# One block for two attentions and two feed-forwards, with stage ends laid into neighbouring stages

## The edit

- The four stages become one block with one set of eight banks; all loops are unrolled. The queue of each engine is written out as slots, and drains and weight work stand in slots of a neighbouring stage: the first attention's drain in the gated feed-forward's tiles 0 to 2, the gated feed-forward's drain in the second attention's tile 0, the second attention's drain in the plain feed-forward's tiles 0 to 2.
- The gated weights are cast by POOL to f32, turned by PE and copied by ACT in the first attention. The second attention's weights are turned and its first two tiles projected in the gated feed-forward. The plain weights' means, signs and turns stand in the second attention's tiles 1 to 6.
- In the gated feed-forward a tile's norm is spread over two further tiles, with two buffers for the centred tile; the high part of the hidden block and the affine of the norm go from DVE to ACT.
- Scores and maxima load 128 columns of weights instead of 82 (`qs_flat`, `ks_flat`, 46 columns of padding); the outputs' other rows are not read.
- The store of a tile is two transfers, of 80 and of 2 partitions.

```diff
-        qs = [[sb(f"qs{i}{h}", [P, H // 2, T], F16) for h in range(2)] for i in range(2)]
-        ks = [sb(f"ks{i}", [P, H // 2, T], F16) for i in range(2)]
+        PAD = P - SH
+        qs_flat = [[sb(f"qs{i}{h}", [P, H // 2 * T + PAD], F16) for h in range(2)] for i in range(2)]
+        ks_flat = [sb(f"ks{i}", [P, H // 2 * T + PAD], F16) for i in range(2)]
+        qs = [[q[:, 0:H // 2 * T].rearrange("p (n t) -> p n t", t=T) for q in pair] for pair in qs_flat]
+        ks = [k[:, 0:H // 2 * T].rearrange("p (n t) -> p n t", t=T) for k in ks_flat]
...
         class Norm:
+            def center_of(self, n):
+                return self.xc[(n + len(self.xc) - 1) % len(self.xc)]
...
-                    m = v.tensor_scalar(self.w["xn"][:, c, :], self.w["xn"][:, c, :], vec1[:, 1, c:c + 1], vec1[:, 2, c:c + 1],
-                                        ALU.mult, ALU.add)
+            def act_affine(self, a, n):
+                a.wait_ge(self.s["ln_x2"], n + 1)
+                for c in range(KD):
+                    m = a.activation(self.w["xn"][:, c, :], self.w["xn"][:, c, :], ACT.Identity, scale=vec1[:, 1, c:c + 1], bias=vec1[:, 2, c:c + 1])
                 m.then_inc(self.s["ln_xn"], 1)
...
-        attention(0)
-        feed_forward(0)
-        end_phase()
-        weights0.close()
-        raw_w1 = sb("raw_w1", [P, K1, D])
-        raw_w2 = sb("raw_w2", [P, KD, F1])
-        attention(1)
-        feed_forward(1)
+        end_phase()
+        bank = [ps(f"bank{i}", [P, 512]) for i in range(8)]
+        r1 = sb("r1", [P, 3 * KD * F0])
...
+        class Attention:
...
-                        for x in range(n):
-                            m = pe.matmul(maxb[u % 2][0:SH, x * S:(x + 1) * S],
-                                          qs[par][hh][0:KR, p0 + x, bb * S + qt * SH:bb * S + (qt + 1) * SH],
-                                          ks[par][0:KR, p0 + x, bb * S:(bb + 1) * S], start=True, stop=True)
+                for x in range(n):
+                    q0 = (p0 + x) * T + bb * S + qt * SH
+                    m = pe.matmul(self.maxb[u % 2][:, x * S:(x + 1) * S], qs_flat[par][hh][0:self.KR, q0:q0 + P],
+                                  ks[par][0:self.KR, p0 + x, bb * S:(bb + 1) * S], start=True, stop=True)
+                m.then_inc(s["mm"], 1)
...
-                        for kt in range(2):
-                            m = pe.matmul(expb[g % ER][0:SH, kt * S:(kt + 1) * S],
-                                          ks[par][0:KX, c * JJ + jj, bb * S + kt * SH:bb * S + (kt + 1) * SH],
-                                          qs[par][hh][0:KX, c * JJ + jj, bb * S:(bb + 1) * S], start=True, stop=True)
+                for kt in range(2):
+                    k0 = (c * JJ + jj) * T + bb * S + kt * SH
+                    m = pe.matmul(self.expb[g % self.ER][:, kt * S:(kt + 1) * S], ks_flat[par][0:self.KX, k0:k0 + P],
+                                  qs[par][hh][0:self.KX, c * JJ + jj, bb * S:(bb + 1) * S], start=True, stop=True)
+                m.then_inc(s["sc"], 1)
...
+            def when(self, i):
+                if self.first:
+                    return dict(QK=0, HIGH=23, VAL=7)
+                return dict(QK=1, HIGH=5, VAL=6) if i else dict(QK=20, HIGH=24, VAL=26)
...
+        class Gated:
+            M, UR, DN, HI, HD = K0, 2, 3, 6, 3
...
+            def pe_turn(self, pe, b):
+                claim(pe, 1, self.s["wt"], b + 1)
+                for n in range(4 * b, 4 * b + 4):
+                    w, r = divmod(n, KD * self.M)
+                    if w < 2:
+                        c, m = divmod(r, self.M)
+                        src = r1[:, (w * KD * self.M + m * KD + c) * P:(w * KD * self.M + m * KD + c + 1) * P]
+                    else:
+                        m, c = divmod(r, KD)
+                        src = r1[:, (w * KD * self.M + c * self.M + m) * P:(w * KD * self.M + c * self.M + m + 1) * P]
+                    pe.wait_ge(self.s["cast"], w + 1)
+                    mm = pe.transpose(bank[1][:, (n - 4 * b) * P:(n - 4 * b + 1) * P], src, ident[:, :])
+                mm.then_inc(self.s["turn"], 1)
+            def pe_slot(self, pe, i, m):
+                self.up(pe, i, m)
+                if self.M * i + m >= self.DN:
+                    self.down(pe, *divmod(self.M * i + m - self.DN, self.M))
+                if m == 0 and i >= 3:
+                    self.norm_back2(pe, i - 3)
+                if m == 1 and i >= 2:
+                    self.norm_var(pe, i - 2)
+                if m == 4 and i >= 1:
+                    self.norm_mean(pe, i - 1)
+                if m == 5 and i >= 2:
+                    self.norm_back(pe, i - 2)
+            def high(self, act, i, m):
+                s, n0 = self.s, self.M * i + m
+                act.wait_ge(s["hid"], n0 + 1)
+                if n0 >= self.HI:
+                    act.wait_ge(s["dn"], n0 - self.HI + 1)
+                act.activation(g_hh[:, m, :], g_hid[:, m % self.HD, :], ACT.Copy).then_inc(s["hh"], 1)
+            def act_slot(self, act, i, m):
+                self.silu(act, i, m)
+                if self.M * i + m >= 1:
+                    self.high(act, *divmod(self.M * i + m - 1, self.M))
+                if m == 1 and i >= 3:
+                    self.affine_hi(act, i - 3)
+                if m == 5 and i >= 1:
+                    self.ln.act_square(act, i - 1)
+            def dve_slot(self, v, i, m):
+                if m == 3 and i >= 1:
+                    self.update(v, i - 1)
+                self.hidden(v, i, m)
+                if m == 0 and i >= 3:
+                    self.ln.dve_scale2(v, i - 3)
+                if m == 1 and i >= 2:
+                    self.root_first(v, i - 2)
+                if m == 2 and i >= 2:
+                    self.ln.steps(v, i - 2, range(1, 2))
+                if m == 3 and i >= 2:
+                    self.root_last(v, i - 2)
+                if m == 4 and i >= 1:
+                    self.ln.dve_center(v, i - 1)
+                if m == 5 and i >= 2:
+                    self.ln.dve_scale(v, i - 2)
...
+        class Plain:
...
+            def dve_scales(self, v, w):
+                s = self.s
+                dst, src, n = ((alpha1, raw_w1, D), (alpha2, raw_w2, F1))[w]
+                v.wait_ge(s["w_in"], 32)
+                v.tensor_reduce(dst[:, :], src, AX.X, ALU.add, apply_absolute_value=True).then_inc(s["alpha"], 1)
+                v.wait_ge(s["alpha"], 2 * w + 1)
+                v.tensor_scalar(dst[:, :], dst[:, :], 1.0 / n, None, ALU.mult).then_inc(s["alpha"], 1)
+            def act_sign(self, act, j):
+                if j % 4 == 0:
+                    act.wait_ge(self.s["alpha"], j // 2 + 1)
+                part = r1[:, 512 * j:512 * j + 512]
+                act.activation(part, part, ACT.Sign).then_inc(self.s["sign"], 1)
+            def sp_out(self, sp, l):
+                s = self.s
+                rows = out.rearrange("b s d -> (b s) d")[l * T:(l + 1) * T, :].rearrange("(q p) d -> p q d", p=SH)
+                sp.wait_ge(s["ot"], 2 * l + 2)
+                sp.dma_start(rows[0:80], p_ot[0:80, :, :]).then_inc(s["out"], 16)
+                sp.dma_start(rows[80:SH], p_ot[80:SH, :, :]).then_inc(s["out"], 16)
...
+            @block.tensor
+            def _(pe):
...
+                for i in range(NT):
+                    for g in range(NS):
+                        att0.pe_step(pe, i, g)
+                        if 1 <= i <= 5 and g in (17, 29) and (i, g) != (5, 29):
+                            ffn0.pe_turn(pe, 2 * (i - 1) + g // 29)
+                att0.weighted_at(pe, LAST, NS)
+                for i in range(NT):
+                    for m in range(K0):
+                        ffn0.pe_slot(pe, i, m)
+                        if i == 0 and m == 0:
+                            att0.weighted_at(pe, LAST, NS + 2)
+                            att0.weighted_at(pe, LAST, NS + 4)
+                            att0.norm_back(pe, LAST - 1)
+                        if i == 0 and m in (3, 4):
+                            att0.project(pe, LAST, m - 3)
+                        if i == 1 and m == 0:
+                            att0.norm_mean(pe, LAST)
+                        if i == 1 and m == 2:
+                            att0.norm_var(pe, LAST)
+                        if i == 1 and m == 5:
+                            att0.norm_back(pe, LAST)
+                        if (i, m) in ((2, 2), (3, 2), (4, 2), (4, 3)):
+                            att1.turn_weights(pe, i - 2 + m - 2)
+                        if i == 5 and m in (1, 2, 3):
+                            for k in ((0,), (1, 2), (3,))[m - 1]:
+                                att1.qk(pe, 0, k)
+                        if (i, m) in ((5, 4), (6, 1)):
+                            for kt in range(2):
+                                att1.values(pe, 0, i - 5, kt)
+                        if i == 6 and m in (2, 3, 4):
+                            for k in ((0, 1), (2,), (3,))[m - 2]:
```

(131 more changed lines are left out.)

1946 lines of the change are left out of this document (1006 added, 940 removed).

## The computation

```python
h = L0_tok(x);  h = concatenate([h, txt], axis=1)            # (16, 164, 256)
h = h + L0_attn(layernorm(h))
h = h + L0_ffn(layernorm(h))      # (silu(x @ wg.T) * (x @ wu.T)) @ wd.T, int weights / 127, 768 hidden
h = h + L1_attn(layernorm(h))     # x + 0.1 * (softmax(clip(q @ k.T * scale)) @ v @ Wo.T + bo)
h = h + L1_ffn(layernorm(h))      # gelu(x @ bw1.T + b1) @ bw2.T + b2, bw = mean|w| * sign(w), 1024 hidden
```

## Baseline

| | before |
|---|---|
| median of 3 runs | 1073.24 us (1072.33 to 1078.49) |
| profiled execution: time, span | 1074.44 us, 1072.4 us |
| mean granted TensorE clock | 0.84 of full speed |
| busy share of the span | PE 75%, DVE 67%, ACT 44%, POOL 36% |
| first attention, 160 to 470 us: PE, DVE, ACT, POOL busy | 263.81, 209.42, 172.19, 120.83 us; clock 0.91 |
| plain feed-forward, 970 to 1058 us: the same | 78.88, 38.46, 47.04, 51.67 us; clock 1.00 |
| last stretch, 1058 to 1072 us: the same | 1.17, 0.60, 1.08, 0.00 us; clock 0.55; DMA 35 GB/s |
| DVE's affine of the gated feed-forward's norm (`ln_xn<-ln_xn,vec`), 16 times | 6.5 us in all |

### One profiled run, no edit

One profiled execution on the slowest core, in us unless ns is written; L12 is line 12 of the kernel. 1 busy time (PEld: TensorE's weight loads), 2 busy tenths in 40 slices (PEclk: granted clock), 3 DMA queues, 4 the chain that ended last, 5 costly groups with the idle time before them and its releaser, 6 DMA issues. The chain is left out here.

```text
span 1072.4 us, 20850 instructions
## 1 busy us (share of the span) xinstructions
PE 807.4 (75%) x6984; PEld 501.4 (47%) x6984; DVE 713.5 (67%) x1613; ACT 472.6 (44%) x980; POOL 386.0 (36%) x614
## 2 busy tenths in 40 slices
PE   0665668988888888764988765698888988638993
PEld 0542335655555555433654433454455554325662
DVE  7768365686686686544788864287878799744442
ACT  1112324655655654441222212465666655424552
POOL 9301423244454442230444441112324423315562
PEclk9886768899999988666999986878788777659997
DMA  7000242312312301001000002943234440000000
GB/s 214 1 0 1 98 87 33 65 30 37 65 35 30 63 25 40 2 1 40 1 2 0 0 1 95 147 76 57 52 59 75 76 51 2 1 1 5 34 29 34
DMA packets 65191, 44.59 MB, mean 42 GB/s; under 512 B 10240, under 2 KB 63808, under 8 KB 65120
## 3 DMA queue, kind: packets, MB, share of 16 engines
q1 hardware_dynamic: 65120, 43.68, 20.5%
HBM read 30.05 MB, written 13.43 MB: 41 GB/s over the span
## 5 line engine op out<-in xcount | busy, mean ns | idle before, releaser
L419 PE MATMUL at<-qs,ks 114*82 114x164 f16 (+1 forms) x1024 | 165.9, 270 | 34.5 <-ACT pr L583 14.2
L437 PE MATMUL at<-pr,vp 82*32 82x164 f32 x2048 | 146.6, 366 | 10.0 <-ACT pr L586 9.9
L419 PEld LDWEIGHTS at<-qs,ks 114*82 114x82 f16 (+1 forms) x1024 | 103.7, 134 | 105.3 <-DVE pr L724 30.1
L701 DVE TENSOR_REDUCE mx<-at 82x3 f32<-82x492 f32 (+1 forms) x192 | 112.9, 605 | 46.6 <-PE at L382 45.1
L724 DVE TENSOR_SCALAR pr<-at 82x328 f32<-82x328 f32 x256 | 112.4, 488 | 44.3 <-PE at L419 43.7
L1236 POOL TENSOR_TENSOR hl<-hid,hh 128x328 f16<-128x328 f32 x112 | 91.8, 819 | 115.6 <-DVE hh L1160 115.6
L583 ACT ACTIVATE pr<-at 82x328 f32<-82x328 f32 x256 | 105.8, 436 | 61.3 <-PE at L419 58.3
L841 POOL TENSOR_TENSOR ol<-on,oh 128x164 f16<-128x164 f32 x64 | 31.9, 498 | 211.9 <-ACT oh L618 211.9
L586 ACT ACTIVATE pr<-pr 82x1312 f32<-82x1312 f32 x64 | 82.9, 1295 | 35.1 <-DVE pr L724 35.0
L382 PE MATMUL at<-ks,qs 112*82 112x164 f16 x512 | 76.0, 257 | 17.9 <-DVE mx L701 17.7
L335 POOL TENSOR_TENSOR qkl<-qc,qkh 128x328 f16<-128x328 f32 x56 | 45.2, 808 | 94.6 <-ACT qkh L575 94.2
(11 more groups left out here) (239 smaller groups left out, 1532.9 us busy)
## 6 DMA issues: line engine op xcount, KB each, us to landing
qs<-bounce SPq DMA_DIRECT2D x112, 82.0 KB, 3.2
ks<-bounce SPq DMA_DIRECT2D x112, 82.0 KB, 4.0
bounce<-qkh SPq DMA_DIRECT2D x32, 164.0 KB, 2.3
bounce<-qkl SPq DMA_DIRECT2D x32, 164.0 KB, 2.7
out<-ot SPq DMA_DIRECT2D x8, 328.0 KB
tx<-in_txt SPq DMA_DIRECT2D x4, 512.0 KB, 6.6
raw_w<-in_L_ffn_w SPq DMA_DIRECT2D x2, 1024.0 KB, 7.0
xs<-in_x SPq DMA_DIRECT2D x3, 576.0 KB, 7.0
```

The source lines that it names most:

```text
L419: m = pe.matmul(expb[g % ER][0:SH, kt * S:(kt + 1) * S], ks[par][0:KX, c * JJ + jj, bb * S + kt * SH:bb * S + (kt + 1) * SH], qs[par][hh][ ...
L437: m = pe.matmul(avb[c][32 * jj:32 * jj + 32, hh * S:(hh + 1) * S], vp[par][:, bb, kt, c * JJ + jj, hh, :], pr[:, t % PR, jj, kt * S:(kt + ...
L701: v.tensor_reduce(mx[:, bb, qt, 8 * hh + p0:8 * hh + p0 + n], maxb[u % 2][0:SH, 0:n * S].rearrange("p (h k) -> p h k", h=n), AX.X, ALU.max ...
```

## Timing with the edit

The edit saved 6.6% of the run time.

| | before | changed |
|---|---|---|
| median | 1073.84 us (1072.33 to 1078.49) | 1003.51 us (1001.8 to 1005.85) |
| ratio to before | | 0.9339 (95% interval 0.9319 to 0.936) |
| span of the profiled execution | 1072.4 us | 1000.9 us |
| mean granted TensorE clock | 0.84 | 0.876 |

What follows compares the result with a forecast made beforehand. The prediction took the stage, not an engine's total, to set the time at the hand-overs, where one tile's chain runs alone. Its terms summed to -101 us from 1073.84 us, likeliest 972 us, range 930 to 1020.

Steps and rivals of the forecast that it cites:

- Main cause: At the three hand-overs (36, 48, 38 us) one tile's chain runs alone with PE at low clock; moving it into neighbouring stages saves time.
- first hand-over: Between first attention and gated feed-forward: 36 us go, about 17 come back as drain and turns of f32 weights, -19 us.
- second hand-over: Between gated feed-forward and second attention: 48 us go, 5 stay, -43 us.
- its drain in the second attention's first tile: The second attention's first tile carries the gated feed-forward's last norms, +8 us.
- third hand-over: Between second attention and plain feed-forward: 38 us go, about 20 come back as DVE also gets the absolute means, -18 us.
- gated feed-forward, without the drain: Cast and affine leave DVE, PE then limits and takes in the second attention's first projections, -8 us net.
- wide weight loads: Second attention's loads widened from 82 to 128 columns, helping only where PE waits for loads, -14 us.
- last store: At the kernel's end, the store split at 80 partitions may spread over more DMA engines, -7 us.
- The other side, 1090 us by stalls in every tile: In-order queues stall on interleaved drains and shared bank 1, longer program adds fetches: 1090 us; chance of slower 0.02.

## Looking back

### Why the prediction was right, and which steps failed

The time fell from 1073.84 to 1003.51 us; 972 us, between 930 and 1020, were forecast. The direction and the main cause were right, the gain of 101 us was too large by about 31.

**Main cause: right.** The prediction said that the hand-overs (the gaps between one stage's own work and the next one's), where PE is half idle at a low clock, set time that no other work hides. In the profiled executions those three gaps shrank from 129 to 9 us. With only the drains put back between the stages the changed kernel took 1033.8 us: the drains' place is worth 30 us, 74 us less at the hand-overs and 42 us more inside the stages. With the second attention's weight work put back there as well it took 1069.1 us, 0.9915 of the time before. That run overstates the weight work by some 13 us: its second hand-over took 66.2 us against 52.9 in the kernel before, in part because it turned the weights through one bank in series. The gated and the plain feed-forward's weight work was not put back by itself, and the single block with unrolled loops was not taken out: what these give is open.

**The terms of the sum** (us, from the lengths of the hand-overs and stages in the profiled executions; what a drain cost inside a stage is read from the run with the drains put back):

| term | forecast | measured | made up of |
|---|---|---|---|
| first hand-over | -19 | -12 | 31.8 left it, 17.3 came back as the drain in the gated feed-forward, 2.7 in the first attention |
| second hand-over | -43 | -51 | 51.3 left it |
| its drain in the second attention's first tile | +8 | +15 | the stage fell by 14.7 with the drains put back |
| third hand-over | -18 | -19 | 36.6 left it, 10.0 came back as the drain in the plain feed-forward, 1.0 beside it, 6.6 in the second attention, put down to the plain weights that it now makes |
| gated feed-forward, without the drain | -8 | +3 | 122.2 before, 125.2 with the drains put back |
| wide weight loads | -14 | in the attentions above | at most 3 in the kernel before |
| last store | -7 | -7.5 | |
| sum | -101 | -72 | |

The single numbers are good to a few us: the first attention alone took 314.9 to 318.8 us in the changed kernel and its variants. The 29 us that are missing are the loads, the gated feed-forward, the second attention's first tile and the first hand-over, against 8 us that the second hand-over gave beyond its forecast. The median still fell into the range because the range was 90 us wide.

**"-14 us for wide weight loads": failed.** The loads did get shorter, 140 to 110 ns in the second attention. But in the kernel before with wide loads and the split store alone the two attentions took only 1.5 and 1.2 us less. About half of the idle time ahead of those loads ends with the exponential or the clip, and shorter loads do not shorten that. The prediction did say that a shorter load helps only where PE waits for loads, but put 14 us on it without a row that shows such a wait; the row it read named the clip as the releaser.

**"PE then limits the gated feed-forward, -8 us net": failed.** The stage went from 122.2 to 142.5 us. The first attention's drain, which the forecast counted at the first hand-over, accounts for 17.3 of the 20.3 us, and the second attention's weight work for 3.2. By itself, with all foreign work taken out, the stage took 122.0 us: the relief of DVE and the norm over two tiles gave nothing. PE did not become the limit. The norm's waits on PE went away (19.1 us before), but in six of the tiles PE now waited for DVE's update of hT, 18.4 us in all and up to 3.3 at a time. The update stands in DVE's queue behind two Newton steps whose products take up to 1.58 us instead of 0.31 beside a GpSimd instruction; and after most of these waits PE ran at about half clock. With the update moved one slot forward the stage by itself took 108.8 us, so this one position cost 13 us. In the whole changed kernel the same move gave 4 to 6 us (999.7 us).

**The second attention's first tile: too cheap by 7 us.** It rose from 29.8 to 46.9 us and went back to 30.0 with the drains out of it. DVE was already busy for 83% of that stage (201.7 of 242 us). In this tile it got 16.3 us more work (37.1 us busy instead of 20.7), and the tile grew by 17.1 us. That DVE sets the tile is read from these numbers; no run moved DVE's part alone.

**The store: right.** 7 us forecast, 7.5 measured after the last gelu, and 8.2 in the kernel before with the split store.

**The other side, 1090 us by stalls in every tile: did not come.** The attentions' steady tiles stayed at about 41 and 32 us, though turns and drains now stand in them. The longer program fetched 1.23 MB of instructions instead of 0.92.

### What to carry to other kernels

A hand-over is worth what its chain takes, less what the same instructions cost inside the next stage; here 42 of 74 us of drains came back (17.3 of 23.8 at the first hand-over, 14.7 of 25.4 at the second, 10.0 of 24.6 at the third), but only 3 of some 26 us of weight work, which stood in a stage whose PE was idle for 18.6 us. After moving work off a busy engine, look at what still stands ahead of the one result that another engine waits for: here one position in an in-order queue took back the whole 13 us. A shorter instruction is worth little where the idle time before it ends with another engine's result.

### What the runs showed of the hardware

**DVE is held up for about as long as a GpSimd instruction lasts.** In the gated feed-forward the Newton products that read two operands from SBUF take 0.31 to 0.33 us when no GpSimd instruction is in flight as they begin. Before the change 14 of 24 products of one kind took 0.82 us, all begun beside a GpSimd instruction of 0.82 us. In the changed kernel 17 of 24 squares began beside one, took 0.95 us in the mean and up to 1.6, and the other seven 0.32. The hidden block's product, with one operand from PSUM, stayed at 0.50 us throughout. The Trainium skill, "SBUF — State Buffer", section "Who interferes with whom", says: "A DVE instruction with two SBUF inputs contends with a GpSimd instruction that reads SBUF". The trace agrees: 1.58 us beside a GpSimd instruction of 1.58 us, against 0.31 us.

**A wait of 3.3 us on PE mostly costs clock too.** With nothing but its own tiles in the gated feed-forward, the granted clock was 1.00 (2.4 GHz) ahead of each of five such waits, and after four of them 0.50 to 0.57 in the next 3.3 us, mostly the lower level (1.2 GHz). With the update moved forward, waits of at most 1.8 us left it at 1.00 over the whole stage. The length of the wait alone does not decide it: in the kernel before, two of six waits of 1.8 to 1.9 us in this stage were followed by 0.53 and 0.54, and one of the five of 3.3 us by 1.00. The shorter waits gave back 7.1 us of idle time and 6.1 us of PE's busy time, so the clock was nearly half of the gain.

**A load of 128 columns is faster than one of 82.** f16 loads for the scores took 127 and 140 ns at 82 columns and 103 and 110 ns at 128, in the kernel before with only these loads and the store changed. The Trainium skill, "TensorE: Matmul & The Clock Gate", section "Weight-path perf modes — Fast Weight Load (FWL) and DoubleRow", says that the faster load is on when the number of weights is 128 and their type is not FP32. The trace agrees in direction.

**The store as 80 and 2 partitions moved four times as fast as the one of 82.** Of the last store before the change and of the changed one (start:end, and at the line's end the share of 16 DMA engines and GB/s):

```profile
1063.50:1071.50 8.00, 0.00 (x0) 0.00 (x0) 0.00 (x0) 0.00 (x0) 0.00 (x0) 0.50 0.12 42
```

```profile
998.00:1000.00 2.00, 0.00 (x0) 0.00 (x0) 0.00 (x0) 0.00 (x0) 0.00 (x0) 0.50 0.62 168
```

The Trainium skill, "DMA: Bandwidth & Descriptors", section "Why a DMA increments its semaphore by 16 and not by 1", says that a transfer runs on the largest number of engines up to 16 that divides the slowest dimension of both its access patterns. By that page's rule it would be 2 engines for 82 and 16 for 80 (an estimate). The trace agrees: a share of 0.12 is 2 of 16, and with the split it is 0.62 over the whole 2 us.
